# A four-layer graph network: all scatters of node codes moved into the destination stage

### What is the reference?

```python
x = layernorm(x + L0(x, src, dst, edge_weight))   # 3 sparse products Z = A Z, then [X Z1 Z2 Z3] @ W + b
x = layernorm(x + L1(x, edge_attr))               # sums, means, maxima of edge attributes by destination; an MLP 128->256->128
x = layernorm(x + L2(x, edge_index))              # attention over edges: q[dst] . k[src], softmax by destination, skip
x = layernorm(x + L3(x, edge_weight, src, dst))   # (x + 3 * A x) / 4
return x
```

### Which lines change?

The source stage keeps its gathers alone. In the destination stage each group's four gathers are followed by that group's four scatters, so that the stage issues 400 of them instead of 200.

```diff
-            def v_scatter(odd):
-
-                def stage(i, s):
-                    g = i * SL + s
-                    if s % 2 != odd:
-                        return
-                    for t, (index, rows) in enumerate(zip(cols(s_q, g), cols(s_v, g))):
-                        pool.indirect_dma_start(
-                            out=VQ, out_offset=bass.IndirectOffsetOnAxis(ap=index, axis=0), in_=rows, in_offset=None,
-                            bounds_check=E_PAD - 1, oob_is_err=False).then_inc(S("placed_v"), 16)
-                return stage
-
-            steps(pool, EI, (z_gather(3), 0), (v_scatter(0), 0), unrolled=True)
+            steps(pool, EI, (z_gather(3), 0), unrolled=True)
...
-            steps(pool, EI, (dst_gather, 0), (v_scatter(1), 0), unrolled=True)
+            def v_scatter(i, s):
+                g = i * SL + s
+                for t, (index, rows) in enumerate(zip(cols(s_q, g), cols(s_v, g))):
+                    pool.indirect_dma_start(
+                        out=VQ, out_offset=bass.IndirectOffsetOnAxis(ap=index, axis=0), in_=rows, in_offset=None,
+                        bounds_check=E_PAD - 1, oob_is_err=False).then_inc(S("placed_v"), 16)
+
+            steps(pool, EI, (dst_gather, 0), (v_scatter, 0), unrolled=True)
```

### What does the profiler show before the change?

One profiled execution on the slowest core, in us unless ns is written; L12 is line 12 of the kernel. 1 busy time (PEld: TensorE's weight loads), 2 busy tenths in 40 slices (PEclk: granted clock), 3 DMA queues, 4 the chain that ended last, 5 costly groups with the idle time before them and its releaser, 6 DMA issues.

```text
span 8728.9 us, 105683 instructions
## 1 busy us (share of the span) xinstructions
PE 5077.1 (58%) x26540; PEld 3504.1 (40%) x26540; DVE 4586.3 (53%) x8424; ACT 2794.3 (32%) x5600; POOL 4779.5 (55%) x4823
## 2 busy tenths in 40 slices
PE   0277788877771111688888899987776761111111
PEld 0155566656660000566666444444444431111110
DVE  8744666666665555344444333347777772222222
ACT  0144455544440000344444222226666650000000
POOL 0144455536544444444443565656666657777777
PEclk9999999998885555899999999997777765555555
DMA  0023566669887777554544555543333332222221
GB/s 16 27 77 79 156 184 183 185 165 216 219 204 174 187 188 187 140 150 144 150 145 130 159 158 159 162 136 97 94 97 94 96 83 65 65 65 65 66 65 58
DMA packets 900114, 1110.76 MB, mean 127 GB/s; under 512 B 147618, under 2 KB 508976, under 8 KB 899878
## 3 DMA queue, kind: packets, MB, share of 16 engines
q1 hardware_dynamic: 746378, 857.87, 31.9%
q0 software_dynamic: 153600, 251.49, 14.1%
HBM read 639.93 MB, written 480.87 MB: 128 GB/s over the span
## 4 chain that ended last, share of the span: by engine, by line
PE 21%; POOL 12%; DVE 9%; issue 9%; ACT 7%; DVEq 1%; DMA 0%; ACTq 0%; POOLq 0%; SPq 0%
PE bank L938 5%; POOL gat L645 4%; POOL xT L645 4%; POOL out_rows L658 3%; PE bank L888 3%; ACT x L1110 3%; PE bank L927 2%; PE bank L924 2%; PE bank L926 2%; PE bank L1030 2%; PE bank L844 2%; DVE zT L1823 1%; ACT mbuf L1080 1%; PE bank L884 1%; PE bank L894 1%
## 5 line engine op out<-in xcount | busy, mean ns | idle before, releaser
L844 PE MATMUL bank<-ident,gat 128*128 128x128 f32 x2800 | 570.0, 340 | 2143.4 <-DVE zT L1684 2084.1
L844 PEld LDWEIGHTS bank<-ident,gat 128*128 128x128 f32 x2800 | 405.0, 177 | 2308.1 <-issue 1766.8
L1080 ACT ACTIVATE mbuf<-t 128x512 f32<-128x512 f32 x500 | 315.5, 631 | 2288.2 <-DVE t L1895 1350.4
L938 PE MATMUL bank<-W2s,hT 128*128 128x128 f32 x6400 | 870.8, 292 | 0.0
L938 PEld LDWEIGHTS bank<-W2s,hT 128*128 128x128 f32 x6400 | 793.0, 202 | 93.4 <-issue 93.4
L924 PE MATMUL bank<-x1T,W1x 128*128 128x512 f32 x1600 | 802.0, 614 | 19.3 <-ACT x1T L1072 15.7
L1667 DVE TENSOR_TENSOR gat<-gat,pays 128x512 f32<-128x512 f32 x400 | 273.1, 683 | 963.8 <-DMA gat<-X,pays 953.5
L671 POOL DMA_INDIRECT pays<-PAY,s_q x400 | 383.1, 958 | 658.9 <-DMA PAY<-payl 338.0
L645 POOL DMA_INDIRECT gat<-in_x_rows,s_src x400 | 381.1, 953 | 576.7 <-PE bank L844 482.6
L645 POOL DMA_INDIRECT gat<-Z2E,pays x400 | 402.5, 1006 | 500.9 <-PE bank L844 361.9
L658 POOL DMA_INDIRECT out_rows<-x,d_out x400 | 448.1, 1120 | 382.2 <-ACT x L1110 287.6
(11 more groups left out here) (340 smaller groups left out, 12054.4 us busy)
## 6 DMA issues: line engine op xcount, KB each, us to landing
X<-x SPq DMA_DIRECT2D x700, 256.0 KB, 2.3
fB<-row_s_same SPq DMA_DIRECT2D x400, 256.0 KB, 4.7
xT<-in_x_fm SPq DMA_DIRECT2D x200, 256.0 KB, 4.8
out_rows<-x SPq DMA_DIRECT2D x200, 256.0 KB, 2.5
ffB<-rows_last_notlast SPq DMA_DIRECT2D x100, 512.0 KB, 5.4
Z1T<-zT SPq DMA_DIRECT2D x100, 256.0 KB, 2.1
Z1E<-zE SPq DMA_DIRECT2D x100, 256.0 KB, 2.2
Z2T<-zT SPq DMA_DIRECT2D x100, 256.0 KB, 5.5
```

The lines of the kernel that those rows point to most:

```text
L844: mm = pe.transpose(dst[:, t, :], tiles[t], ident[:, :])
L938: mm = pe.matmul(bMLP[:, t, :], hT[h][s][:, t * P:(t + 1) * P], W2s[:, h, :], start=False, stop=h == HC - 1, skip_group_check=True)
L1080: act.activation(sq[k % 3][s % 2], [bT1, t2[s], bSK, t2[s]][k][:, :, :], ACT.Square).then_inc(S(f"squared{k}", s), 1)
```

### How long did it take before?

| | |
|---|---|
| time, median of 3 runs | 8723.58 us (8719.47 to 8726.76) |
| profiled execution, its own time | 8730.84 us |
| its span | 8728.9 us |
| PE busy | 5077.1 us (58%) |
| POOL busy | 4779.5 us (55%) |
| DVE busy | 4586.3 us (53%) |
| ACT busy | 2794.3 us (32%) |
| granted TensorE clock, 3486 to 4770 us (source stage) | 0.98 |
| granted TensorE clock, 4777 to 5810 us (destination stage) | 0.96 |

### What was predicted before the run?

TensorE paced the destination stage at 10.26 us a group; GpSimd at 10.65 us starts the last gather at 5835 us, plus 23 us ends the stage near 5858 us, 11 us later: 8737 us, range 8718 to 8763 us.

### Did it help?

Change in run time: +0.45%.

The changed kernel takes 8773.45 us (median of 10 runs, 8751.36 to 8793.09) beside 8734.95 us for the kernel before in 10 runs, the three of the first table among them: a ratio of 1.0045, with a 95% interval of 1.0032 to 1.0059, so it is slower by more than the noise. The profiled execution of the changed kernel took 8791.95 us, near the top of its runs: it is 61.1 us longer than the profiled one of before, where the medians differ by 38.5 us. Which term is then smaller is not shown.

The account below looks back on a forecast made before the run.

Parts of the forecast that it names:

- The mechanism: Destination stage: TensorE paces at 10.26 us a group; GpSimd, with eight transfers a group, goes from well below to about that.
- relief in the source stage: Source stage: GpSimd already waited 482.6 us for TensorE, so 200 scatters fewer only lengthen that wait; gain about nothing.
- the pace, taken as 10.65 us: Destination stage: GpSimd's time a group for eight transfers; puts the last group's fourth gather at 5835 instead of 5803.6 us.
- the sums of medians (10.2 us) and of means (10.7 us): Destination stage, GpSimd a group: four gathers, four scatters and eight issues of 0.30 us, by median or mean transfer times.
- 20 us of lead: Destination stage's end: two TensorE steps of lead from four gather buffers are used up; 23 of 43.3 us stay.
- the sum had 11: Destination stage's end: near 5858 us, 11 us later than 5846.9 us.

### Why was the prediction wrong?

**The mechanism was right.** The prediction said that TensorE sets the pace of the destination stage at 10.26 us a group, that GpSimd, with eight indirect transfers a group, comes to about that pace, and that relief in the source stage is worth about nothing (it was worth 7.4 us, see below). The trace shows GpSimd without any idle time but for one wait of 15.3 us near the start of the stage, and TensorE waiting 54.3 us for gathers where it waited for none before. With three scatters a group in the stage instead of four the gathers ran in 1030.2 us, with four in 1096.6 us: a threshold, as two engines at one pace would have it.

**The main cause of the 0.45%.** GpSimd's issue time became the pace of the destination stage, and VectorE's carry scan, with both inputs in SBUF, made that time longer: the gathers took 1096.6 instead of 1026.3 us. With one input of that scan moved to PSUM and all 400 scatters left in the stage, they took 1047.4 us and the ratio to the kernel before fell from 1.0045 to 1.0006 (0.9996 to 1.0015), not told apart from no change. The same edit in the kernel before gave 1.0007 and 1026.1 us for the gathers. So 49.2 of the 70.3 us are the scan's holding. The other 21.1 us are what eight transfers a group cost without it: they alone take 10.28 us (4771.55 to 4781.83 us, from one group's first gather to the next's, ahead of the first scan), just TensorE's pace, so whatever else delays GpSimd, the wait at the start and the layernorm's product, then lengthens the stage. The source stage, 7 to 10 us shorter in the kernels that left it without scatters, gives part of that back.

**The step that failed: the pace, taken as 10.65 us.** It was set between the sums of medians (10.2 us) and of means (10.7 us) read before the change, as if the longer transfers were a fixed property. They were meetings with the scan, and what one costs depends on where in the scan it falls. Before, GpSimd paused 61 times in the stage for a buffer, and in 57 of these cases the gather behind the pause started 0.87 to 0.92 us behind the scan's start, late in the scan, and took 1.14 to 1.17 us. The changed kernel issues back to back, the median start lies 0.21 us behind the scan's, and a transfer takes up to 2.01 us. About as many scans met a transfer (95 of 100, and 96 before), but the holding rose from an estimated 34 to 62 us, and no idle time pays for it any more. GpSimd's own pace came to 10.88 us a group. The wait of 15.3 us, ahead of the fifth group, is a second piece of the same miss: the sum had 99 steps at one pace and no term for the first fill of the four buffers. With it the pace is 11.04 us, and 99 x 0.39 = 39 us more than forecast, 23 by the transfers and 15 by the wait. The kernel before showed the meetings in its timeline and in the gap between median and mean, but the forecast took the mean as a price.

**A second term that failed: 20 us of lead.** The prediction let a stage paced by GpSimd give back two steps of TensorE at its end, 23 instead of 43.3 us from the last gather to the load of the codes. It measured 40.6 us. Before the change the last gather started 9.5 us ahead of the turn that used it, and in the changed kernel 6.8 us ahead, so there were 2.7 us to give back. Four buffers gave so little lead because a buffer stays taken for some 27 us from the turn of its rows to their addition to the MLP's output (5771.7 to 5798.9 us near the end of the stage before), more than half of the four groups' time. At the forecast pace without that credit the stage would have ended some 18 us later than forecast.

**A third, small: the source stage.** It was to gain about nothing; in the profiled runs it became 7.4 us shorter (1290.7 to 1283.3 us). Over all profiled kernels it took 1290.7 and 1291.9 us with 200 scatters, 1285.3 us with 100, and 1280.6 to 1283.3 us with none. So it goes with the number of scatters left there, but what in them costs it was not tested.

Together the three terms, 39 + 18 - 7 = 50 us, account for the profiled runs, in which the two stages became 60 us longer where the sum had 11. By the medians the change cost 38.5 us where 13 had been forecast; the kernel before, too, had a median 11.4 us higher in its ten runs than in the three that the forecast started from, which is about as much as the 10.5 us by which the changed kernel's median lies above the forecast's upper bound of 8763 us.

**Not the cause.** The 4-byte writes: with 400 scatters issued and next to nothing written the ratio was 1.0038 (1.0023 to 1.0052), and the gathers took 1085.7 us. TensorE's clock: the granted clock between 4900 and 5800 us fell from 0.97 to 0.94 of the full 2.4 GHz, but GpSimd, the engine that paced, was not waiting for TensorE in that stretch; where it was no longer held by the scan, with all scatters still in the stage, the clock read 0.97 again. The fall went with the waits for gathers, 54.3 us in the one case and 5.8 us in the other.

### What carries over to other kernels?

Moving work onto an engine that is off the path is free only up to the pace of the engine that is on it, so add up busy time and issue gaps for one group, add what other engines do to that busy time once the idle gaps are gone, and add the waits of the first fill, which a slower engine's pace had hidden. When the mean of a GpSimd transfer is well above its median, look in the timeline at what VectorE runs at the starts of the long ones, and how far into it they start, before taking either number as a price: the moment of the start can move with the change. Here one operand of a VectorE scan moved to PSUM took the holding away without making the scan itself slower.

### What did the runs show of the hardware that was not expected?

An indirect transfer that GpSimd starts during a VectorE instruction with two SBUF inputs is held: it ends about 0.8 us behind that instruction's end, as if it waited for it (1.99 us where the scan still had 1.18 us to run, 1.26 us behind a product that had 0.38 us left). With one of the scan's inputs in PSUM 92 transfers started inside it, and none took over 1.02 us. One that had already started is not touched: a scatter that started at 5279.90 us, 0.06 us ahead of a two-input product of 0.69 us, took 1.00 us. Some that start in the first hundredths of a microsecond of the scan are not touched either: in the kernel before, 18 that started 0.03 or 0.04 us into it took 0.98 us.

The Trainium skill states such a contention in "SBUF — State Buffer", section "Who interferes with whom": "A DVE instruction with two SBUF inputs contends with a GpSimd instruction that reads SBUF". The traces agree, with 1.95 to 1.99 us for a scatter held by the scan, and with 1.02 us once one input was in PSUM. The same section says that the order of issue decides which of the two blocks. The traces agree for the transfer that comes second, and not for the VectorE instruction that does: the product that started 0.06 us behind that scatter took its usual 0.69 us, and in the changed kernel's stage all 106 two-input products and scans that started up to 0.3 us behind a transfer took 0.69 to 0.73 us or 1.27 to 1.28 us.

The price of an indirect transfer to GpSimd is the same whether its 128 four-byte rows are written or dropped by the bound: 1.002 us in the median, with 0.30 us of issue ahead of each.
